# A four-layer graph network: match tiles moved to ScalarE, and the second layer's products row-tiled and reordered

## What was changed

In the first layer the match tiles `eq` and `of` are built by ScalarE, as a Square of the difference and a Relu of one minus it, instead of by VectorE's comparison. In the second layer ScalarE builds `of` in the same way, half a tile in each quad. The features are laid out anew so that scalar parts lie on partitions 0 to 31 and vector parts on 64 to 111, and each half of a product contracts over 64 rows of the array instead of 128. The four products of the next quad are issued ahead of a quad's sums, where it were two.

```diff
@@ first layer, ScalarE (taken from VectorE's matches)
+        def squares(g, rows, neg):
+            for u in range(TILES):
+                ins_ = act.activation(off[:, u, :], rows(u), ACT.Square,
+                                      bias=neg[:, bass.ds(g, 1), u:u + 1].rearrange("p g u -> p (g u)"))
+            ins_.then_inc(act_step, 1)
+        def match_eq(g, b):
+            squares(g, lambda u: row_s[b][:, u * P:(u + 1) * P], t.src_neg)
+            act.wait_ge(act_step, g * 2 + 1)
+            act.activation(eq[b][:], off[:], ACT.Relu, bias=1.0, scale=-1.0).then_inc(eq_done, 1)
+        def match_of(g, b):
+            squares(g, lambda u: t.lanes16[:], t.rel_neg)
+            act.wait_ge(act_step, g * 2 + 2)
+            act.activation(of[b][:], off[:], ACT.Relu, bias=1.0, scale=-1.0).then_inc(of_done, 1)
...
+                sigmoid(g + 1, 1 - b, i + (b + 1))
                 act.wait_ge(mul_done, g + 1)
...
                 act.copy(parts[b][:, 1], rest[0][:]).then_inc(part_done[1], 1)
-                sigmoid(g + 1, 1 - b, i + (b + 1))
+                act.wait_ge(of_done, g + 1)
+                match_eq(g + 1, 1 - b)
                 act.wait_ge(rest_done[1], g + 1)
                 act.copy(parts[b][:, 2], rest[1][:]).then_inc(part_done[2], 1)
+                act.wait_ge(eq_done, g + 2)
+                match_of(g + 1, 1 - b)
@@ second layer, VectorE
-            dve.tensor_reduce(f[:, :, 8:16], pr[:].rearrange("p t s u i -> p (t s) u i"), AX.X,
-                              ALU.add).then_inc(dots_done[q], 1)
+            for s in range(2):
+                ins_ = dve.tensor_reduce(f[:, :, s, 8:16], pr[:, :, s], AX.X, ALU.add)
+            ins_.then_inc(dots_done[q], 1)
...
-                if half == 1:
-                    dve.wait_ge(mm_done, g * 2 + 2)
-                    match_of(g + 1, 1 - b)
                 contract(3)
@@ second layer, ScalarE
-            act.copy(featT[nth % 2][0:FEAT], p_turn[0:FEAT, :]).then_inc(turn_copied, 1)
-
+            act.copy(featT[nth % 2][:], p_turn[:]).then_inc(turn_copied, 1)
+
+        def match_of(g, b, half, n):
+
+            for u in range(half * QUAD, half * QUAD + QUAD):
+                ins_ = act.activation(off[:, u - half * QUAD, :], t.iota_f[:], ACT.Square,
+                                      bias=t.rel_neg[:, bass.ds(g, 1), u:u + 1].rearrange("p g u -> p (g u)"))
+            ins_.then_inc(act_step, 1)
+            act.wait_ge(act_step, n)
+            act.activation(of[b][:, half * QUAD:half * QUAD + QUAD, :], off[:], ACT.Relu, bias=1.0,
+                           scale=-1.0).then_inc(of_done, 1)
...
                 place((q + 2) % 4, i * 4 + (q + 3))
+                act.wait_ge(mm_done, i * 4 + (q + 1))
+                act.wait_ge(of_done, i * 4 + (q + 2))
+                match_of(i * 2 + (b + 1), 1 - b, q % 2, i * 4 + (q + 3))
@@ second layer, TensorE
+            x = featT[nth % 2][:, u * P:(u + 1) * P]
             for h in range(2):
-                mm = pe.matmul(p_g[u % 2][:, h, 0:HALF], featT[nth % 2][:, u * P:(u + 1) * P],
-                               wa[:, 3 * h:3 * h + 3].rearrange("k m w c -> k (m w c)"), start=True, stop=True)
-            mm.then_inc(g_done, 1)
+                r = 64 * h
+                pe.matmul(p_g[u % 2][:, h, 0:HALF], x[r:r + 64], wa[r:r + 64].rearrange("k m w c -> k (m w c)"),
+                          start=True, stop=True).then_inc(g_done, 1)
...
-                pe.wait_ge(prod_done, n + 1)
-                products(q, 2)
 
                 turn((q + 1) % 4, q + 1, i + (3 if q == 3 else 2))
-                pe.wait_ge(prod_done, n + 2)
-                products(q, 3)
-
                 pe.wait_ge(placed, i * 4 + (q + 1))
                 fetch((q + 2) % 4, i * 2 + (b + 2))
                 pe.wait_ge(turn_copied, i * 4 + (q + 2))
-                for u in range(2):
+                for u in range(QUAD):
                     pe.wait_ge(prod_done, n + (3 + u))
                     products(q + 1, u)
...
+                sums(i, q)
```

More of the change, by code:

```diff
@@ L317, in _ @@
             step(dve, dve.tensor_scalar(t.src_mid[:], t.src_all[:], -float(MID), None, ALU.add))
+            step(dve, dve.tensor_scalar(t.src_neg[:], t.src_mid[:], -1.0, None, ALU.mult))
             step(dve, dve.tensor_scalar(t.src_spill[:], t.src_all[:], -1.0, t.spill[:, 0:1], ALU.mult, ALU.add))
@@ L614, in l0_edges_windows @@
     rows_ready, rows_free, dve_step = k.sem("w0_rows"), k.sem("w0_rows_free"), k.sem("w0_dve")
+    act_step = k.sem("w0_act")
     wts, read, put, added_src = k.sem("w0_wts"), k.sem("w0_read"), k.sem("w0_put"), k.sems("w0_added_src", 4)
@@ L631, in l0_edges_windows @@
     to = [k.sb(f"w0_to{b}", [P, TILES], I32, ctx) for b in range(2)]
+    off = k.sb("w0_off", [P, TILES, P], F32, ctx)
     away = k.sb("w0_away", [P, TILES], F32, ctx)
@@ L672, in _ @@
                 sp.dma_start(cur[b][:], t.l0_dst[bass.ds(w, P), :]).then_inc(read, 16)
-                sp.wait_ge(of_done, g + 1)
+                sp.wait_ge(at_done, g + 1)
+                waited(sp, sp_tick)
+                sp.wait_ge(eq_done, g + 1)
                 waited(sp, sp_tick)
@@ L722, in pick, with match_at @@
             ins_.then_inc(oh_done, 1)
-        def matches(g, b):
+        def match_at(b):
             dve.tensor_scalar(at[b][:].rearrange("p u e -> p (u e)"), row_d[b][:], t.lane[:, 0:1], None,
                               ALU.is_equal).then_inc(at_done, 1)
[L728 to L737, removed]
         dve.wait_ge(loaded[0], 16 * LOADS)
@@ L741, in _ @@
             pick(0, c)
-        matches(0, 0)
+        match_at(0)
         with dve.Fori(0, NITER) as i:
@@ L781, in _ @@
                                   t.src_all[:, bass.ds(g, 1), :].rearrange("p g u -> p (g u)"), ALU.add).then_inc(to_done, 1)
-                dve.wait_ge(mm_done, g + 1)
-                matches(g + 1, 1 - b)
+                match_at(1 - b)
     @block.scalar
@@ L794, in sigmoid @@
                            ACT.Sigmoid).then_inc(sig_done, 1)
+        def squares(g, rows, neg):
[11 more added lines that the diff above has]
+            act.activation(of[b][:], off[:], ACT.Relu, bias=1.0, scale=-1.0).then_inc(of_done, 1)
         sigmoid(0, 0, 1)
+        match_eq(0, 0)
+        act.wait_ge(eq_done, 1)
+        match_of(0, 0)
         with act.Fori(0, NITER) as i:
@@ L968, in l1_weight_scales, with l1_tiled_parts, l1_tiled_scales @@
     step(dve, dve.tensor_scalar(wa[:, 2:n_outputs], wa[:, 2:n_outputs], PW_V, None, ALU.mult))
+def l1_tiled_parts(wa, wb):
+    parts = []
+    for s in range(2):
+        for kind, m, i in ((0, 0, 0), (1, 0, 1), (0, 1, 2), (1, 1, 3), (0, 2, 4)):
+            parts.append((wa, 16 * s + 8 * kind, m, i, 8 * s))
+        parts.append((wb, 16 * s + 8, 2, 6, 8 * s))
+        for c in range(3):
+            parts.append((wa, 64 + 16 * c + 8 * s, c, 5, 8 * s))
+            parts.append((wb, 64 + 16 * c + 8 * s, c, 6, 8 * s))
+    return parts
+def l1_tiled_scales(dve, step, wa, wb):
+    step(dve, dve.tensor_scalar(wb[0:32, 2], wb[0:32, 2], 1.5 ** 0.5, None, ALU.mult))
+    step(dve, dve.tensor_tensor(wa[0:32, 2], wa[0:32, 2], wb[0:32, 2], ALU.add))
+    step(dve, dve.tensor_scalar(wa[0:32, 0:2], wa[0:32, 0:2], PW_S, None, ALU.mult))
+    step(dve, dve.tensor_scalar(wa[0:32, 2], wa[0:32, 2], PW_V, None, ALU.mult))
+    v, y = wa[64:P], wb[64:P]
+    step(dve, dve.tensor_scalar(y, y, -(1.5 ** 0.5) / 3.0, None, ALU.mult))
+    step(dve, dve.tensor_scalar(v, v, INV_SQRT3, None, ALU.mult))
+    step(dve, dve.tensor_tensor(v, v, y, ALU.add))
+    step(dve, dve.tensor_scalar(v, v, PW_V, None, ALU.mult))
 def l1_edges_general(k, t, ctx):
@@ L1288, in l1_edges_windows @@
         k.sem("w1_turned"), k.sem("w1_turn_copied"), k.sem("w1_g"), k.sem("w1_prod"), k.sem("w1_sum"))
+    act_step, pool_step = k.sem("w1_act"), k.sem("w1_pool")
     tanh_done, msg_done, mm_done, dve_step = k.sem("w1_tanh"), k.sem("w1_msg"), k.sem("w1_mm"), k.sem("w1_dve")
@@ L1299, in l1_edges_windows @@
     of = [k.sb(f"w1_of{b}", [P, TILES, P], F32, ctx) for b in range(2)]
-    wa = k.sb("w1_wa", [P, M, MOUT, MUL], F32, ctx)
-    wb = k.sb("w1_wb", [P, M, MOUT, MUL], F32, ctx)
+    wa = k.sb("w1_wa", [P, 3, MOUT, MUL], F32, ctx)
+    wb = k.sb("w1_wb", [P, 3, MOUT, MUL], F32, ctx)
     xg = [k.sb(f"w1_xg{q}", [P, QUAD, 2, D], F32, ctx) for q in range(4)]
     pr = k.sb("w1_pr", [P, QUAD, 2, 8, 3], F32, ctx)
-    feat = [k.sb(f"w1_feat{i}", [P, QUAD, 2, 40], F32, ctx) for i in range(2)]
+    feat = [k.sb(f"w1_feat{i}", [P, QUAD, P], F32, ctx) for i in range(2)]
     featT = [k.sb(f"w1_featT{i}", [P, QUAD * P], F32, ctx) for i in range(2)]
+    off = k.sb("w1_off", [P, QUAD, P], F32, ctx)
     prod = [k.sb(f"w1_prod{i}", [P, 2, HALF // MUL, MUL], F32, ctx) for i in range(QUAD)]
@@ L1318, in l1_edges_windows @@
     w2_d = ins["L1_W2"]
-    parts = l1_weight_parts(wa, wb)
+    parts = l1_tiled_parts(wa, wb)
     @block.sync
@@ L1386, in _ @@
         for i in range(2):
```

(54 more changed lines are left out.)

## The computation

```python
# first layer (L0)
h2 = _fcnn(x, W1b, b1b, W2b, b2b)
s = jax.nn.sigmoid(edge_features)
seg = jnp.concatenate([edge_index[0], edge_index[1]])
nbr = jnp.concatenate([edge_index[1], edge_index[0]])
s2 = jnp.concatenate([s, s], axis=0)
denom = EPS_DENOM + jax.ops.segment_sum(s2, seg, num_segments=N)
msg = s2 / denom[seg] * h2[nbr]
agg = jax.ops.segment_sum(msg, seg, num_segments=N)
...
# second layer (L1)
xs = jnp.concatenate([x[edge_src, :8], x[edge_dst, :8]], axis=1)
xv = jnp.concatenate([x[edge_src, 8:].reshape(E, 8, 3), x[edge_dst, 8:].reshape(E, 8, 3)], axis=1)
h = 2.0 ** 0.5 * jax.nn.relu(emb @ W1 / 10.0 ** 0.5)
w = (h @ W2 / 16.0 ** 0.5).reshape(E, 7, MUL, MOUT)
wa_s, wb_s, wa_g, wb_g, wc, wd, we = [w[:, i] for i in range(7)]
s_out = PW_S * (jnp.einsum('eu,euw->ew', xs, wa_s) + INV_SQRT3 * jnp.einsum('eui,ei,euw->ew', xv, y1, wb_s))
g_out = ...
v_out = ...
s_act = TANH_GAIN * jnp.tanh(s_out)
gates = TANH_GAIN * jnp.tanh(g_out)
edge_ftr = jnp.concatenate([s_act, (gates[:, :, None] * v_out).reshape(E, 24)], axis=1) * norm[:, None]
return jax.ops.segment_sum(edge_ftr, edge_dst, num_segments=N)
```

## Where the time went without the edit

| what | before |
|---|---|
| time of the runs, median | 4080.03 us |
| profiled execution: time, span | 4081.1 us, 4079.5 us |
| mean granted clock of TensorE | 0.849 |
| busy TensorE / VectorE / ScalarE / GpSimd, whole span | 2855.1 / 3200.0 / 920.3 / 2102.2 us |
| first layer's edges, 180 to 1070 us: TensorE / VectorE / ScalarE / GpSimd | 704.74 / 857.00 / 193.78 / 758.45 us of 890 |
| second layer's edges, 1180 to 2300 us: the same | 896.40 / 981.67 / 207.22 / 434.33 us of 1120 |
| first layer, 300 to 900 us: the tiles `eq` and `of` on VectorE | 58.7 and 50.5 us busy, 280 instructions each |

### Profiler output for the unedited kernel

One profiled execution on the slowest core, in us unless ns is written; L12 is line 12 of the kernel. 1 busy time (PEld: TensorE's weight loads), 2 busy tenths in 40 slices (PEclk: granted clock), 3 DMA queues, 4 the chain that ended last, 5 costly groups with the idle time before them and its releaser, 6 DMA issues. The chain is left out here.

```text
span 4079.5 us, 91616 instructions
## 1 busy us (share of the span) xinstructions
PE 2855.1 (70%) x31142; PEld 2035.9 (50%) x31194; DVE 3200.0 (78%) x6744; ACT 920.3 (23%) x1661; POOL 2102.2 (52%) x1599
## 2 busy tenths in 40 slices
PE   3688878887257877878787637777358787748834
PEld 2577767776234444444444337777212222247722
DVE  2699999999568888888888746777269999858823
ACT  1122222222011111112112101111145555501111
POOL 0388888888333433334344238888166666601100
PEclk9988898889678888888888768888589999979955
DMA  3444444444421111111111165555242222344410
GB/s 40 96 61 61 61 62 61 61 62 61 58 36 20 19 21 21 18 21 19 20 20 19 18 74 71 67 71 68 21 70 62 67 62 63 61 91 84 81 38 5
DMA packets 415710, 203.35 MB, mean 50 GB/s; under 512 B 328872, under 2 KB 364552, under 8 KB 415636
## 3 DMA queue, kind: packets, MB, share of 16 engines
q1 hardware_dynamic: 281060, 152.84, 16.5%
q0 software_dynamic: 134608, 50.03, 16.0%
HBM read 160.49 MB, written 42.21 MB: 50 GB/s over the span
## 5 line engine op out<-in xcount | busy, mean ns | idle before, releaser
L706 POOL DMA_INDIRECT l_src<-w_rows_s,w_to x416 | 769.3, 1849 | 161.0 <-issue 109.8
L1561 PE MATMUL w_pg<-w_wa,w_featT 128*128 128x384 f32 x1672 | 745.1, 585 | 1.7 <-DVE w_prod L1445 0.8
L838 PE MATMUL w_p_g<-h2p,w_oh 128*128 128x96 bf16 x10600 | 551.9, 219 | 174.7 <-DVE w_oh L720 174.7
L838 PEld LDWEIGHTS w_p_g<-h2p,w_oh 128*128 128x128 bf16 x10600 | 527.6, 106 | 210.3 <-DVE w_oh L720 209.9
L720 DVE TENSOR_SCALAR w_oh<-w_row_s,node_id 128x1024 bf16<-128x1024 f16 x1325 | 548.6, 481 | 10.2 <-DMA w_emb<-in_embU 10.2
L2304 POOL DMA_INDIRECT m_xg<-t_x,m_idx x432 | 408.1, 945 | 273.8 <-DMA m_row<-in_dst_idx 146.7
L2354 DVE TENSOR_REDUCE m_red<-m_ps 128x1 f32<-128x1024 f32 x416 | 494.3, 1219 | 14.2 <-issue 8.9
L1445 DVE TENSOR_TENSOR w_prod<-w_pg,hid 128x768 f32<-128x768 f32 x416 | 395.8, 951 | 108.8 <-PE w_pg L1561 100.9
L1351 POOL DMA_INDIRECT w_xg<-t_x,w_idx x424 | 407.9, 962 | 136.3 <-issue 133.8
L1850 POOL DMA_INDIRECT l_src<-w_rows,w_to x208 | 405.9, 1951 | 107.5 <-issue 56.1
L1561 PEld LDWEIGHTS w_pg<-w_wa,w_featT 128*128 128x128 f32 x1672 | 348.0, 227 | 188.1 <-issue 66.7
(11 more groups left out here) (299 smaller groups left out, 3749.1 us busy)
## 6 DMA issues: line engine op xcount, KB each, us to landing
m_row<-in_dst_idx SPq DMA_DIRECT2D x55, 512.0 KB
w_row_s<-src_row SPq DMA_DIRECT2D x108, 256.0 KB
w_row_d<-dst_rel SPq DMA_DIRECT2D x108, 256.0 KB
w_row<-dst_rel SPq DMA_DIRECT2D x108, 256.0 KB
w_feat<-in_edge_feat SPq DMA_DIRECT2D x54, 128.0 KB
m_xg<-t_x,m_idx POOLq DMA_INDIRECT x432, 2.4
l_dst<-w_rows POOLq DMA_DIRECT2D x52, 132.0 KB, 3.4
w_xg<-t_x,w_idx POOLq DMA_INDIRECT x424, 2.4
```

Of the source, the lines that this page charges most:

```text
L706: pool.indirect_dma_start(out=t.l0_src[n][:], out_offset=bass.IndirectOffsetOnAxis(ap=to[b][:, u:u + 1], axis=0), in_=rows_s[b][:, u, :], ...
L838: mm = pe.matmul(p_g[b][:, u, :], oh[c][:, j, u * P:(u + 1) * P], t.h2p[:, c * BC + j].rearrange("p a d -> p (a d)"), start=False, stop=False)
L1561: mm = pe.matmul(p_g[u % 2][:, h, 0:HALF], featT[nth % 2][:, u * P:(u + 1) * P], wa[:, 3 * h:3 * h + 3].rearrange("k m w c -> k (m w c)"), ...
```

## Forecast, written ahead of the run

First layer: GpSimd and VectorE both full, 10 us saved. Second layer: VectorE sets the pace, but the loop through row copy, add and gathers makes it 40 us slower. Net about 30 us slower: 4110 us, range 4030 to 4190.

## Timing with the edit

The kernel now needs 1.6% more time.

The time after is 4143.53 us (median of 3 runs, 4134.54 to 4145.49) against 4080.03 us: an estimated 1.0159 of the time before, 95% interval 1.013 to 1.0187. Slower, as forecast, but by 63.5 us and not by 30. The profiled execution has a span of 4141.9 us and a mean granted clock of TensorE of 0.792, where it was 0.849.

What follows compares the result with a forecast made beforehand.

Steps and rivals of the forecast that it cites:

- The mechanism that was forecast: Second layer: sums behind the next quad's fourth product delay row copy, add, gathers and dots; 0.8 us per group longer.
- second-layer term: Second layer: the group gets 0.8 us longer, times 52 groups, 40 us slower.
- The rows come about 4.2 us later.: Second layer: product (0.8 to 1.5 us), sums (1.2) and copy (0.3) after the second multiply delay the rows 4.2 us.
- 2.6 us saved ahead of it: Second layer: 2.6 us saved ahead of the delayed rows, set against their 4.2 us.
- where tanh comes late: Second layer: tanh comes late behind ScalarE's new squares, some 0.4 us more per group.
- the slack: Second layer, kernel before: gathered rows land at 1621.4, dots start at 1622.5, so 1.2 us can absorb delay.
- the ring: Second layer: gathers of two later quads wait for a finished group's add, which waits for its row copy; 0.8 us longer.
- first-layer term: First layer: moving the match tiles off VectorE saves only 0.2 us per group, 10 us over 52 groups.
- GpSimd keeps its 17 us: First layer: eight scattered adds per group, 1.85 us each and about 0.3 us between, stay at 17.2 us.
- the case in which the time falls: First layer: adds shorten to near 1.6 us, saving some 95 us, time about 4015 us; chance of faster 0.25.

## Review

### Why the prediction was right in direction and too small

**The main cause is the order of TensorE's queue in the second layer.** With four products of the next quad ahead of a quad's sums, the sums wait for the next quad's second multiply, since the fourth product's PSUM buffer is free only then. In the kernel before, this order alone made the time 4194.68 us against 4068.49 (1.0318, 1.0301 to 1.0336). With the whole change but the old order put back, the time was 3891.13 us against 4061.64 (0.9586), where the change itself stands at 1.0159. The first layer's part alone is worth 73 us the other way (3995.81 us against 4068.49). The measured 63.5 us are about what is left of the new order and of this gain.

**In the changed kernel the order costs more than alone.** In the kernel before it takes the second layer's group from 22.3 to 24.8 us. With the old order, ScalarE's sum tile and the row tiles bring the group to 20.1 us; with the new order the same parts leave it at 25.05. So the order costs 2.5 us per group alone and 4.9 in the changed kernel, where it uses up what the other parts would have saved.

**The mechanism that was forecast is there.** The prediction said that the copy of a group's summed rows would come later, that GpSimd issues the next gathers only behind the add of those rows, and that VectorE's dots would then wait for the gathers. After the change VectorE waits 62.6 us in 40 groups for gathered rows, where it had waited for none. With the gathers alone moved one quad ahead that wait was 0.0, and the time fell from 1.0159 to 0.9887 of the time before.

**Its second-layer term was mis-sized: 0.8 us per group forecast, 2.7 measured** (25.05 us against 22.33; 141 us over the stage, not 40). Two steps failed. The times below are read from one group of each kernel. Two lines of the kernel before, from an odd quad's dots to the next quad's first multiply, and a stretch of 150 us of the kernel before and of the one after (length; busy time and count of TensorE, its loads, VectorE, ScalarE, GpSimd; granted clock):

```profile
1600.40 0.42 DVE L1401 TENSOR_TENSOR w_pr<-w_xg,nvec 128x96 f32<-128x96 f32 x2
...
1611.54 0.96 DVE L1445 TENSOR_TENSOR w_prod<-w_pg,hid 128x768 f32<-128x768 f32 x1 [0.31 <-issue]
```

```profile
1500.00:1650.00 150.00, 122.19 (x550) 75.14 (x550) 130.68 (x271) 27.65 (x78) 60.85 (x63) 0.83 0.12 19
```

```profile
1500.00:1650.00 150.00, 103.03 (x482) 60.15 (x481) 108.41 (x210) 45.26 (x141) 52.05 (x55) 0.60 0.10 18
```

- *"The rows come about 4.2 us later."* From a quad's first multiply to the end of the row copy it was 1.35 us (1611.54 to 1612.89) and became 6.78 (1614.99 to 1621.77): 5.4 later. The fourth product took 1.65 us and not 0.8 to 1.5, the sums 1.91 and not 1.2. The lengths forecast were those at the clock of before, 0.83 in this stretch; after the change it shows 0.60, that is, mostly the lower of TensorE's two levels. The row tiles are what lowered it: with full-height products and all else as after the change, the clock was 0.92, the sums took 0.97 us, and the time was 0.9963 of the time before. The same stretch shows 0.70 with row tiles and the old order, and 0.85 with full-height products and the new one.
- *"2.6 us saved ahead of it", with 0.4 us lost "where tanh comes late".* From the dots to the next first multiply it was 11.14 us (1600.40 to 1611.54) and became 9.70 (1605.29 to 1614.99): 1.4 saved. The rest went into the wait for tanh, 1.66 us of it in this stretch. I had put tanh behind ScalarE's squares alone. It also stands behind the copy of the turned features, these behind the sums of the quad before, and these behind the second multiply of the quad itself. Over the stage the wait became 4.9 us per group. The larger part falls in a group's other quad (4.22 us in the group shown), while the gathers are still on their way, and does not lengthen this ring. With tanh alone moved ahead of the squares, the time was 0.9892 of the time before.

From the end of the copy to the dots behind the gathers it was 9.63 us (1612.89 to 1622.52) and became 8.66 (1621.77 to 1630.43): the slack, forecast at 1.2 us, gave 1.0. So the group shown is 5.4 - 1.4 - 1.0 = 3.0 us longer, against 2.7 over the stage.

**No single wait held the ring.** Taking tanh ahead of the squares, issuing the gathers earlier, and undoing the row tiles each gave about 2 us per group (22.9, 22.96 and 23.15 us against 25.05). By the lines of the trace all three lie on the same ring, so that each pays by itself. None came near the 20.1 us that the old order gave.

**The first-layer term was mis-sized too: 10 us forecast, 67 us measured in the trace.** The step that failed was "GpSimd keeps its 17 us". Eight adds with 0.3 us between them had filled the stage, and I took that for what GpSimd can do. After the change the adds still fill the stage, but the same eight take 15.9 us: their mean fell from 1854 to 1687 ns, while shortest and median stayed (1542 and 1723 ns before, 1541 and 1722 after). Only the long ones went: of 1.81 us or more there were 113 of 279, and then 1 of 302. The prediction had named this, with adds near 1.6 us, as the case in which the time falls. (Its sum for that case is 10 us off: 4080 and 40 less 95 us are 4025 us, not 4015.) So the 3.1 us per group taken from VectorE were worth 1.3.

That the total came within 34 us of the forecast is in part luck: the second layer's loss was forecast 101 us too small and the first layer's gain 57 us too small, and the two errors partly cancel.

Why the long adds shortened is not settled; no run took VectorE's work away without its results. That VectorE had less to do beside them does not explain it by itself. Two adds of the kernel before, with VectorE's work beside each:

```profile
612.47 1.70 DVE L729 TENSOR_SCALAR w_eq<-w_row_s,src_mid 128x128 bf16<-128x128 f16 x8
...
613.12 1.54 POOL L706 DMA_INDIRECT l_src<-w_rows_s,w_to  x1 [0.30 <-issue]
...
614.96 2.33 POOL L706 DMA_INDIRECT l_src<-w_rows_s,w_to  x1 [0.30 <-issue]
...
615.11 2.06 DVE L720 TENSOR_SCALAR w_oh<-w_row_s,node_id 128x1024 bf16<-128x1024 f16 x5
```

The compares that VectorE lost had stood beside the shortest adds (36 of the 39 under 1.6 us had over 1 us of compares beside them). All 113 long ones had over 1 us of builds of the tile `oh` beside them, which the change left in place. So what an add meets, and when, has changed with the rest of the group. The Trainium skill says, in "SBUF — State Buffer", section "SBUF: two separate sides", that while VectorE runs certain fast modes GpSimd can't write the descriptors of its DMAs. Long adds beside the `oh` builds are in line with that; the trace does not decide it, since no run changed VectorE's modes by themselves.

### What to carry to other kernels

To take an instruction "out of the way" in an in-order queue, follow what it released: here the sums released the row copy, the add, the gathers and, through the queue behind them, tanh. Work put ahead of it must not wait for something later than what it had waited for itself; here a product that needs the next quad's second multiply did. An engine whose instructions stand back to back has not thereby a fixed pace: compare its mean with its shortest and median first. And a TensorE duration read at one granted clock (sums of 0.97 us) need not hold in the changed kernel (1.91 us).

### What the runs showed of the hardware

Two row tiles of 64 rows ran at the same time: after the change the records of a product's two halves start in pairs 6 ns apart, and the four took 0.92 us where the clock was high and 1.65 where it was low; full-height products took 1.56 us in a stretch with a granted clock of 0.92. The Trainium skill says in "TensorEngine Tiling (Array Packing)", "Key Properties", that different tiles can execute in parallel, and in "Theoretical Speedup" it gives up to 2x for 64 rows; the trace agrees, with 1.7. On the ring that gain went back: the stretch shows a granted clock of 0.60 with row tiles and 0.92 without, in the same order. Why the clock fell under row tiles stays open. Here is a tiled product with the old order put back, while the clock was high:

```profile
1610.78 0.92 PE L1619 MATMUL w_pg<-w_wa,w_featT 64*128 64x384 f32 x4
```

In the first layer ScalarE built a match tile in 2.44 us for eight 128x128 Squares and 1.06 us for the 128x1024 Relu; VectorE's eight compares for the same tile had taken 1.43 to 1.70 us.
